# The double normalisation ahead of the experts: second factor from the first variance, rows scaled by ScalarE

## The diff under test

A new function, `twice_norm`, takes the place of `turned_norm(..., twice=True)` in the experts stage; the other use of `turned_norm` stays. The rows after the first normalisation have the mean 0 and the variance v / (v + EPS) up to rounding, where v is the variance before it. GpSimd computes this from the first variance and the first factor, adds EPS, and takes the second power. There is no second statistics pass. ScalarE multiplies `once` by the second factor, tile by tile, into `rows`, between its copies of transposed rows. Transposes, copies into xT and stores are as before. The loops over the groups are unrolled in the program.

```diff
+def twice_norm(nc, H, idn, xT, gamma_beta, store_to):
...
+    with ExitStack() as part:
+        pt = Store(nc, part, "moe_norm")
+        stats = pt.sb("stats", [P, 2, TT, 6])
+        mean_var = pt.sb("mean_var", [P, 2, TT, 2])
+        var = pt.sb("var", [P, 2, TT])
+        power = pt.sb("power", [P, TT])
+        rstd = pt.sb("rstd", [P, 2, TT])
+        square = pt.sb("square", [P, TT])
+        rstd2 = pt.sb("rstd2", [P, 2, TT])
+        once = pt.sb("once", [P, 2, TT, D])
+        rows = pt.sb("rows", [P, 2, TT, D])
+        turned = pt.ps("turned", [C2, 2, 2, SEQ])
+        normed, var_done, rstd_done, pool_steps = pt.sem("normed"), pt.sem("var_done"), pt.sem("rstd_done"), pt.sem("pool_steps")
+        power_set, once_done, rows_done = pt.sem("power_set"), pt.sem("once_done"), pt.sem("rows_done")
+        turned_done, copied, added = pt.sem("turned_done"), pt.sem("copied"), pt.sem("added")
+        stored = [pt.sem("stored_even"), pt.sem("stored_odd")]
+        with nc.Block() as block:
+
+            @block.vector
+            def _(dve):
+                def statistics(g):
+                    half = g % 2
+                    if g >= 2:
+                        dve.wait_ge(pool_steps, (g - 1) * 4)
+                    for k in range(TT):
+                        dve.bn_stats(stats[:, half, k, :], H[:, g * TT + k, :]).then_inc(normed, 1)
+                    dve.wait_ge(normed, g * 2 * TT + TT)
+                    for k in range(TT):
+                        dve.bn_aggr(mean_var[:, half, k, :], stats[:, half, k, :]).then_inc(normed, 1)
+                    dve.wait_ge(normed, g * 2 * TT + 2 * TT)
+                    dve.tensor_scalar(var[:, half, :], mean_var[:, half, :, 1], EPS, None, ALU.add).then_inc(var_done, 1)
+
+                def normalise(g):
+                    half = g % 2
+                    dve.wait_ge(rstd_done, g + 1)
+                    if g >= 2:
+                        dve.wait_ge(rows_done, (g - 1) * TT)
+                    for k in range(TT):
+                        dve.tensor_scalar(once[:, half, k, :], H[:, g * TT + k, :], mean_var[:, half, k, 0:1], rstd[:, half, k:k + 1],
+                                          ALU.subtract, ALU.mult).then_inc(once_done, 1)
+                    dve.wait_ge(once_done, (g + 1) * TT)
+                    dst = H[:, g * TT:g * TT + TT, :]
+                    dve.tensor_tensor(dst, dst, once[:, half, :, :], ALU.add).then_inc(added, 1)
+
+                statistics(0)
+                for g in range(GROUPS):
+                    if g + 1 < GROUPS:
+                        statistics(g + 1)
+                    normalise(g)
+
+            @block.gpsimd
+            def _(pool):
+                pool.memset(power[:, :], -0.5).then_inc(power_set, 1)
+                pool.wait_ge(power_set, 1)
+                for g in range(GROUPS):
+                    half, n = g % 2, g * 4
+                    pool.wait_ge(var_done, g + 1)
+                    if g >= 2:
+                        pool.wait_ge(rows_done, (g - 1) * TT)
+                    pool.tensor_tensor(rstd[:, half, :], var[:, half, :], power[:, :], ALU.pow).then_inc(rstd_done, 1)
+                    pool.wait_ge(rstd_done, g + 1)
+                    pool.tensor_tensor(square[:, :], mean_var[:, half, :, 1], rstd[:, half, :], ALU.mult).then_inc(pool_steps, 1)
+                    pool.wait_ge(pool_steps, n + 1)
+                    pool.tensor_tensor(square[:, :], square[:, :], rstd[:, half, :], ALU.mult).then_inc(pool_steps, 1)
+                    pool.wait_ge(pool_steps, n + 2)
+                    pool.tensor_scalar(square[:, :], square[:, :], EPS, None, ALU.add).then_inc(pool_steps, 1)
+                    pool.wait_ge(pool_steps, n + 3)
+                    pool.tensor_tensor(rstd2[:, half, :], square[:, :], power[:, :], ALU.pow).then_inc(pool_steps, 1)
+                    pool.wait_ge(pool_steps, n + 4)
+
+            @block.tensor
+            def _(pe):
+                for g in range(GROUPS):
+                    half = g % 2
+                    pe.wait_ge(rows_done, (g + 1) * TT)
+                    if g >= 2:
+                        pe.wait_ge(copied, (g - 1) * 2)
+                    for c in range(2):
+                        for k in range(TT):
+                            last = pe.transpose(turned[:, half, c, P * k:P * k + P], rows[:, half, k, C2 * c:C2 * c + C2], idn[:, :])
+                    last.then_inc(turned_done, 1)
+
+            @block.scalar
+            def _(act):
+                def scale_rows(g):
+                    half = g % 2
+                    act.wait_ge(once_done, (g + 1) * TT)
+                    act.wait_ge(pool_steps, (g + 1) * 4)
+                    if g >= 2:
+                        act.wait_ge(turned_done, g - 1)
+                        act.wait_ge(stored[half], 16 * (g // 2))
+                    for k in range(TT):
+                        act.activation(rows[:, half, k, :], once[:, half, k, :], ACT.Copy, scale=rstd2[:, half, k:k + 1]).then_inc(rows_done, 1)
+
+                def copy_turned(g):
+                    act.wait_ge(turned_done, g + 1)
+                    for c in range(2):
+                        act.activation(xT[:, c, g * SEQ:g * SEQ + SEQ], turned[:, g % 2, c, :], ACT.Identity, bias=gamma_beta[:, c, 1:2],
+                                       scale=gamma_beta[:, c, 0:1]).then_inc(copied, 1)
+
+                scale_rows(0)
+                for g in range(GROUPS):
+                    if g + 1 < GROUPS:
+                        scale_rows(g + 1)
+                    copy_turned(g)
+
+            @block.sync
+            def _(sp):
+                for g in range(GROUPS):
+                    half = g % 2
+                    sp.wait_ge(rows_done, (g + 1) * TT)
+                    sp.dma_start(store_to[g * SEQ:g * SEQ + SEQ, :].rearrange("(k p) d -> p k d", p=P), rows[:, half, :, :]).then_inc(stored[half], 16)
+                for half in range(2):
+                    sp.wait_ge(stored[half], 16 * (GROUPS // 2))
 
 
 def neighborhood_stage(nc, H, idn, h2, weights, turned, shifts, const):
@@ -2442,7 +2562,7 @@
                     sp.dma_start(router[:, :, :], router_w.rearrange("(c p) e -> p c e", c=2)).then_inc(small_in, 16)
                     sp.wait_ge(small_in, 48)
 
-            turned_norm(nc, "moe_norm", H, idn, xT, twice=True, gamma_beta=gamma_beta, store_to=x_rows)
+            twice_norm(nc, H, idn, xT, gamma_beta, x_rows)
             route(nc, xT, router, idn, const["routing"], gates, tokens, results, group_expert, E)
         slot_products(nc, idn, gamma_beta, w1, w2, hidden, tokens, results, group_expert, x_rows, y_rows)
         combine_experts(nc, H, gates, y_rows, rows_out, out_stored)
```

## The computation

```python
def _layernorm(x, axis=-1, eps=1e-05):
    m = jnp.mean(x, axis=axis, keepdims=True)
    v = jnp.var(x, axis=axis, keepdims=True)
    return (x - m) / jnp.sqrt(v + eps)
...
    h = h + _L1_ffn_ref(_layernorm(h, axis=-1), L1_ffn_ln_gamma, L1_ffn_ln_beta, L1_ffn_router_w, L1_ffn_w1, L1_ffn_w2)
...
    x = _layernorm(hidden_states, ln_gamma, ln_beta)
    tokens = x.reshape(-1, D)
    logits = tokens @ router_w
```

## The kernel as it stood

| | |
|---|---|
| median of 3 runs | 4989.41 us |
| the profiled execution | 4999.47 us, its span 4997.7 us |
| granted TensorE clock, mean of the span | 0.907 |
| busy: PE, DVE, ACT, POOL | 4162.5, 2889.6, 2135.7, 1114.0 us |
| the stage of the change | from about 3881 to about 3993 us of the span |
| L1014 in it, DVE, the addition of EPS | 32 times, mean 170 ns, 5.4 us |
| PE, DVE, ACT, POOL busy from 3900 to 3950 us | 14.28, 47.35, 10.07, 15.98 us |

### Its profile

One profiled execution on the slowest core, in us unless ns is written; L12 is line 12 of the kernel. 1 busy time (PEld: TensorE's weight loads), 2 busy tenths in 40 slices (PEclk: granted clock), 3 DMA queues, 4 the chain that ended last, 5 costly groups with the idle time before them and its releaser, 6 DMA issues. The chain is left out here.

```text
span 4997.7 us, 72784 instructions
## 1 busy us (share of the span) xinstructions
PE 4162.5 (83%) x20522; PEld 2095.1 (42%) x20522; DVE 2889.6 (58%) x5160; ACT 2135.7 (43%) x4456; POOL 1114.0 (22%) x1298
## 2 busy tenths in 40 slices
PE   4669999896699999958788699699998378999992
PEld 3223333242233333332466466344444235676762
DVE  4978888748788888453344332477777871111113
ACT  2536666624366666332466422365665101111110
POOL 6730000006400000010122100122221204444430
PEclk8879999997699999975799899899999589999996
DMA  6642222104422222000011100444443103433345
GB/s 84 180 120 81 76 76 76 52 0 142 144 77 76 76 76 68 0 6 1 2 25 34 51 0 0 83 86 85 82 82 58 56 1 100 109 98 107 100 102 165
DMA packets 408340, 354.82 MB, mean 71 GB/s; under 512 B 64029, under 2 KB 365776, under 8 KB 408208
## 3 DMA queue, kind: packets, MB, share of 16 engines
q1 hardware_dynamic: 381328, 309.15, 23.9%
q0 software_dynamic: 18432, 37.77, 3.6%
q10 hardware_dynamic: 8448, 6.29, 0.4%
HBM read 246.46 MB, written 105.41 MB: 70 GB/s over the span
## 5 line engine op out<-in xcount | busy, mean ns | idle before, releaser
L796 DVE TENSOR_REDUCE att_neg_max<-att_s_ps 128x1 f32<-128x512 f32 x1536 | 995.2, 685 | 197.4 <-PE att_s_ps L610 190.3
L738 ACT ACTIVATE att_probs<-att_st_ps 128x1024 f32<-128x1024 f32 x768 | 750.0, 1016 | 405.9 <-PE att_st_ps L673 405.8
L610 PE MATMUL att_s_ps<-main_H 96*128 96x512 bf16 x1536 | 556.6, 395 | 97.7 <-DVE att_neg_max L796 62.6
L673 PE MATMUL att_st_ps<-main_H 99*128 99x512 bf16 x1536 | 460.9, 383 | 13.1 <-DMA main_H<-att_max_rows 6.2
L2570 PE MATMUL slots_hid_ps<-slots_xT,slots_w 96*128 96x512 f32 x960 | 419.7, 594 | 0.0
L654 PE MATMUL att_o_ps<-att_probs,att_v_sb 128*32 128x512 f32 x3072 | 410.1, 606 | 1.4 <-ACT att_probs L738 1.4
L2607 ACT ACTIVATE slots_hid<-slots_hid_ps 128x512 f32<-128x512 f32 x240 | 143.3, 597 | 616.8 <-PE slots_hid_ps L2570 616.8
L610 PEld LDWEIGHTS att_s_ps<-main_H 96*128 96x128 bf16 x1536 | 133.0, 97 | 610.5 <-DVE att_neg_max L796 508.9
L2581 PE MATMUL slots_out_ps<-slots_w,slots_hid 128*128 128x192 f32 x1920 | 318.7, 326 | 1.3 <-DVE slots_y L2631 1.3
L2581 PEld LDWEIGHTS slots_out_ps<-slots_w,slots_hid 128*128 128x128 f32 x1920 | 311.1, 190 | 2.0 <-issue 2.0
L2623 DVE TENSOR_SCALAR slots_xT<-slots_turned_ps,experts_gamma_beta 96x512 f32<-96x512 f32 x80 | 61.0, 802 | 415.7 <-PE slots_turned_ps L2558 415.7
(11 more groups left out here) (315 smaller groups left out, 7099.2 us busy)
## 6 DMA issues: line engine op xcount, KB each, us to landing
slots_w<-in_L_ffn_w_dram SPq DMA_DIRECT2D x80, 576.0 KB, 5.0
main_H<-q_parts SPq DMA_DIRECT2D x576, 64.0 KB, 2.2
main_H<-k_parts SPq DMA_DIRECT2D x576, 64.0 KB, 2.2
sets_v_rep<-v_rows SPq DMA_DIRECT2D x256, 128.0 KB, 4.7
v_rows<-proj_v_sb SPq DMA_DIRECT2D x96, 256.0 KB, 3.0
att_v_sb<-v_rows SPq DMA_DIRECT2D x96, 256.0 KB, 2.8
q_parts<-main_H SPq DMA_DIRECT2D x96, 192.0 KB, 2.3
k_parts<-main_H SPq DMA_DIRECT2D x96, 192.0 KB, 2.6
```

Source lines behind the costliest of these rows:

```text
L610: pe.matmul(s_ps[:, m % 2, :], q_sb[0:96, s, h, P * q:P * q + P], k_sb[0:96, s, h, :], start=True, stop=True).then_inc(s_done, 1)
L673: last = pe.matmul(st_ps[:, h, :], k_sb[0:ROWS, s, h, P * t:P * t + P], q_sb[0:ROWS, s, h, :], start=True, stop=True)
L738: act.activation(probs[:, t % 2, 2 * half:2 * half + 2, :], st_ps[:, 2 * half:2 * half + 2, :], ACT.Exp, scale=SCALE).then_inc(exp_done, 1)
L796: dve.tensor_reduce(neg_max[:, s % 2, h, q:q + 1], s_ps[:, m % 2, :], AX.X, ALU.max, negate=True).then_inc(s_read, 1)
```

## Expected

VectorE was taken to bound the stage; 46.5 us removed from it, less 3.5 us for the chain's end and lagging groups, gave 4989 - 43 = 4946 us, 8 times in 10 between 4936 and 4962.

## On the chip

The edit saved 0.9% of the run time.

The kernel takes 4948.27 us (median of 4 runs, 4945.29 to 4951.34) against 4993.1 us for the kernel before, measured again beside it (4988.34 to 4997.85): 44.8 us less, ratio 0.991, 95% interval 0.9893 to 0.9927.

The account below looks back on a forecast made before the run.

Parts of the forecast that it names:

- VectorE as the limit: Middle of the double normalisation stage: VectorE busy 4.93 of 5 us, so what leaves it leaves the end.
- The sum: VectorE in the stage: 46.5 us removed by busy time, less 3.5 us, for a gain of 43 us.
- the second scalings: VectorE in the stage: 64 second scalings leave it, 19.9 us.
- statistics, aggregations and additions of EPS: Removed from VectorE: 64 second statistics 18.1 us, half the aggregations 5.9, half the additions of EPS 2.7.
- the chain's end: End of the stage: 1.5 us taken off the gain for ScalarE at the end of the chain.
- groups in which another engine falls behind: Stage's groups of four tiles: 2 us taken off the gain where GpSimd or ScalarE falls behind.
- more fetches: Unrolled code of the stage adds fetches, part of the case with nothing gained, about 4992 us.
- the 3.5 us given back: Taken off the 46.5 us: 1.5 us for ScalarE at the chain's end, 2 us for groups falling behind.
- The estimate for four multiplications of 192 columns: ScalarE per group: 1.4 to 1.6 us, at most 2.4; with two transposed copies 3.0, at most 3.9.
- GpSimd: it fitted: GpSimd per group: two powers and three small operations with waits, 3.1 to 3.6 us, just under VectorE's 3.9.
- The way to the other side: Stage's groups: GpSimd's own-result and crosswise buffer waits loop at 6.8 us or more, nothing gained; within 0.2%: 0.03.

## Review

### Why the prediction was right

**The outcome.** The prediction was a gain of 43 us and a time of 4946 us; measured were 44.8 us and 4948.27 us.

**The main cause.** The kernel became 44.8 us faster (4993.1 to 4948.27 us) because one stage, the double normalisation ahead of the experts, went from 113.2 to 67.7 us, and it did so because VectorE, which set its pace and still does, has less to do per group of four tiles: the period fell from 6.75 to 3.82 us. Part by part, each measured as the next step: the loops unrolled, 5.0 us (113.2 to 108.2); the second factor from the first variance, with no second statistics and a multiplication by one factor in place of the subtraction and multiplication, 26.4 us (to 81.8); the multiplication moved to ScalarE, 14.1 us (to 67.7). Together 45.5 us. The times of the whole kernel go the same way: 5.3, then 30.4, then 44.8 us less than the kernel before that was timed beside each.

**VectorE as the limit: right.** It was read from 4.93 of 5 us busy on VectorE with the other engines mostly waiting. After the change GpSimd was as good as full too, and busy time could no longer tell the two apart. With GpSimd's three small operations left out, the groups came no faster (56.1 us from the first to the last statistics in both kernels). With VectorE's residual addition left out, the stage fell by 10.9 us to 56.8. So VectorE sets the 3.82 us. But GpSimd is next, with a chain of 3.08 us: of the 0.87 us per group that the addition holds on VectorE's chain, only 0.74 came out.

**The sum: right in total, and partly by luck.** It took 46.5 us off VectorE by busy time (19.9 for the second scalings, 26.7 for statistics, aggregations and additions of EPS), and gave 3.5 back, 1.5 for the chain's end and 2 for groups in which another engine falls behind, so 43 us. Four terms were off.

- What was taken off was too much. A VectorE instruction begins before the one ahead of it has ended, so busy time counts the overlap twice. By the distance between starts in the unrolled kernel, the four scalings of a group hold up 1.16 us and the statistics, aggregations and addition of EPS together 1.56 us, which is 2.72 us and in 16 groups about 43.5 us instead of 46.5.
- The new function has another order, and that costs. The old one let other work run between statistics and their aggregations; the new one lets the aggregations follow at once, and they begin 1.17 us after the start of the statistics instead of 1.04. That is 0.13 us in each group, an estimate of 2 us. The prediction had nothing for it.
- Unrolling was named only as a risk, more fetches, and it gained 5.0 us. In the kernel before, VectorE's next instruction began 0.61 us after the last at each turn of the loop; unrolled it was 0.08 us.
- Most of the 3.5 us given back was not needed. VectorE waited 0.9 us for GpSimd in the whole stage, in the last group, and 1.1 us there before the change. The move of the multiplications to ScalarE took 0.91 us off each of 16 groups, 14.6 us, and gave 14.1, which leaves about 0.5 us for the chain's end.

Without the unrolling the other two parts gave 40.5 us, less than the 43 of the sum; with it 45.5. That the total came so near is luck: some 3 and 2 us too much were taken off, against 5.0 from the unrolling and some 3 of the 3.5 given back. The split by parts hides it too. The part without second statistics gave 26.4 us where the sum had 26.7, but about 4 us of that are the cheaper multiplication (313 ns for 374), which the sum had under the scalings.

**ScalarE: right.** The estimate for four multiplications of 192 columns was 1.4 to 1.6 us, from a 512-column row of 0.60; they took 1.49, and with two copies ScalarE was busy 3.91 of 5 us and set nothing.

**GpSimd: it fitted, but for another reason than argued.** The estimate was 3.1 to 3.6 us per group. Its chain alone is 3.08 us (the period with the residual addition left out). In the changed kernel it filled all of 3.82, because its first power took 1.73 us instead of 1.01. The excess comes from VectorE's residual addition: this power begins 0.09 us after it, the addition reads two tensors in SBUF for 0.96 us, and with it left out the power took 1.01 us. The Trainium skill, page "SBUF — State Buffer", section "SBUF: two separate sides", says that a VectorE operation with two SBUF inputs and a GpSimd operation that reads SBUF exclude each other: the one that starts first has the ports for its whole instruction and the other is blocked. With the addition first, the runs agree in direction and nearly in size: blocked to the addition's end the power would lose 0.87 us, and it lost 0.72. With GpSimd first they do not: in the kernel with GpSimd's small operations left out the addition began 0.06 us after a power of 1.00 us and still took 0.96, and wherever it stands in these kernels it took 957 to 960 ns. In these runs the addition holds up the power, and the power does not hold up the addition. GpSimd's busy time then holds waiting, and so it could be full without being the limit.

**The way to the other side did not come.** A latency loop of 6.8 us or more through the crosswise buffer waits was the named risk; the groups ran at VectorE's 3.82 us.

### What to carry to other kernels

Where one engine is nearly always busy in a stage, what leaves it is the gain, but price it by the distance between starts in the timeline and not by busy time: scalings of 19.9 us held up 18.6, and all that left VectorE about 43.5 instead of 46.5. Look whether the rewrite keeps the order in which other work hid VectorE's waits for its own results; here the new order costs 0.13 us per group, and whether the old order in the new function wins it back was not run. When a rewrite also unrolls a loop, look at the start-to-start distance across the loop's turn and put it into the sum. When two engines both look full, relieve each in turn: one of the two may be waiting inside its instructions.

### What was not expected of the hardware

- At the turn of a loop VectorE's next instruction started 0.61 us after the one before, and 0.08 us in the unrolled program; over the stage with 16 groups this and the smaller gaps came to 5.0 us.
- GpSimd's power over 128 x 4 values takes 1.01 us with its inputs free and 1.73 us when it begins just behind a VectorE addition of two tensors in SBUF. The addition takes 957 to 960 ns in every case, also where it begins 0.06 us after a power. That GpSimd stays right behind the addition from group to group, because its chain of 3.08 us and the stall of 0.72 us together are as long as VectorE's 3.82, is argued and not tested.
- VectorE's aggregations begin 1.17 us after the start of the four statistics that they read when they follow at once, and 1.04 us after the start of four statistics whose own results they do not need.
- On VectorE a tile of 192 columns times one factor took 313 ns, and 374 ns with a subtraction before it, both f32.
